# Latent attention: the result's columns in another order, turned by three wide transposes and two small products instead of eight transposes

### Which function is being tuned?

```
q_r    = einsum('bshq,hqr->bhsr', q_big, W_qr)
scores = einsum('bhsr,bhlr->bhsl', q_r, k_r)
attn   = softmax(scores, axis=-1)
ctx_c  = einsum('bhsl,bld->bhsd', attn, kv_r)     # 16 heads, 56 queries, 64 channels
```

### Which lines change?

Columns are assigned to result groups by `queries_of(c, r)`: of the first six groups, the even ones take 128 queries of heads 0 to 7 and the odd ones the same stretch of heads 8 to 15; the seventh takes the last 64 queries of both. Two neighbouring groups of `osb` (2 x 64 channels) are then one 128 x 128 block, and one transpose turns it into its place in all 128 partitions. The seventh group is turned by two ordinary products with columns of the unit matrix, one for each column half of the array. All of it goes to bank 0, and ACT takes it in one copy of 128 partitions; DVE's copy is gone.

```
-    HALVES = [[], []]
-    for c in range(QTL):
-        for r, many in ((0, 128),) if c != 3 else ((0, 64), (64, 64)):
-            e = (c * 128 + r) // GH
-            HALVES[e].append((c * 128 + r - e * GH, c, r, many))
+    LAST = QTL - 1
+
+    def queries_of(c, r):
+
+        return (c % 2 * GH + (c // 2 * 128 + r)) if c < LAST else r // 64 * GH + LAST * 64
...
-                            last = pe.matmul(sums[r:r + 64, c, :], w[t % ROUND][:, c * 128 + r:c * 128 + r + 64], val[b % 2][:, t, :],
+                            last = pe.matmul(sums[r:r + 64, c, :], w[t % ROUND][:, queries_of(c, r):queries_of(c, r) + 64], val[b % 2][:, t, :],
...
                 def turn_output(b):
                     pe.wait_ge(o_ready, b + 1)
+                    for c in range(0, LAST, 2):
+                        pe.transpose(psW[:, 0, c * 64:c * 64 + 128], osb[:, c:c + 2, :].rearrange("p c n -> p (c n)"), g.ident[:, :])
                     for e in range(2):
-                        for at, c, r, many in HALVES[e]:
-                            last = pe.transpose(psW[0:DC, e, at:at + many], osb[r:r + many, c, :], g.ident[r:r + many, r:r + many])
+                        last = pe.matmul(psW[e * 64:e * 64 + 64, 0, LAST * 64:GH], osb[:, LAST, :], g.ident[:, e * 64:e * 64 + 64],
+                                         start=True, stop=True, tile_position=(0, e * 64))
                     last.then_inc(out_turned, 1)
...
-                                    wait_from(pe, out_taken, 2 * b)
+                                    wait_from(pe, out_taken, b)
...
-                    act.copy(q[0:64, :, b * S:(b + 1) * S], psW[0:DC, 0, 0:GH].rearrange("p (j s) -> p j s", s=S)).then_inc(out_taken, 1)
+                    act.copy(q[:, :, b * S:(b + 1) * S], psW[:, 0, 0:GH].rearrange("p (j s) -> p j s", s=S)).then_inc(out_taken, 1)
...
-                def take_output(b):
-                    dve.wait_ge(out_turned, b + 1)
-                    dve.tensor_copy(q[64:128, :, b * S:(b + 1) * S], psW[0:DC, 1, 0:GH].rearrange("p (j s) -> p j s", s=S)).then_inc(out_taken, 1)
...
-                    for x in range(sum(AFTER[0]) if ahead else 0):
-                        maximum(b + 1, x)
-                    if b:
-                        take_output(b - 1)
                     if ahead:
-                        for x in range(sum(AFTER[0]), NX):
+                        for x in range(NX):
                             maximum(b + 1, x)
...
                 normalise(B - 1)
-                take_output(B - 1)
```

### What does the profiler show before the change?

How to read it: one execution, slowest core, us unless ns; L and a number is a source line. 1 busy time by engine, 2 the same in 40 slices (tenths; PEclk the granted TensorE clock), 3 DMA queues, 4 the chain that set the end, 5 groups by cost and what they waited for, 6 DMA issues and landing times. The chain is left out here.

```text
span 1665.7 us, 39706 instructions
## 1 busy us (share of the span) xinstructions
PE 1561.3 (94%) x17204; PEld 1241.4 (75%) x17216; DVE 925.8 (56%) x1680; ACT 649.0 (39%) x931; POOL 668.1 (40%) x482
## 2 busy tenths in 40 slices
PE   6898899999999998788998999999999999898998
PEld 3474688888888876676665888888888878645565
DVE  4950666666767627865555556565656253467212
ACT  3544344445444433334012444544454323144221
POOL 4415664456544100620976545644462012081101
PEclk9999899999999999998998999999999999999999
DMA  8015564644554123005023655354522030061502
GB/s 217 18 26 133 128 147 113 149 112 114 117 131 96 35 89 96 20 1 144 31 56 82 146 134 125 91 118 113 135 67 61 2 110 8 1 241 47 169 23 64
DMA packets 66413, 154.47 MB, mean 93 GB/s; under 512 B 14924, under 2 KB 44172, under 8 KB 65376
## 3 DMA queue, kind: packets, MB, share of 16 engines
q1 hardware_dynamic: 65472, 150.10, 35.9%
q0 software_dynamic: 768, 1.84, 0.4%
HBM read 87.51 MB, written 5.51 MB: 56 GB/s over the span
## 5 line engine op out<-in xcount | busy, mean ns | idle before, releaser
L1589 DVE TENSOR_REDUCE latent_psW<-latent_psW 128x1 f32<-128x500 f32 x654 | 418.1, 682 | 191.0 <-PE latent_psW L1486 190.5
L1567 ACT ACTIVATE latent_w<-latent_psS 125x896 f32<-125x896 f32 x384 | 351.9, 920 | 435.7 <-PE latent_psS L1504 432.0
L1514 PEld LDWEIGHTS latent_psO<-latent_val,latent_w 125*64 125x64 f32 x10752 | 323.7, 138 | 30.6 <-issue 17.1
L1514 PE MATMUL latent_psO<-latent_val,latent_w 125*64 125x65 f32 x10752 | 341.2, 223 | 1.7 <-issue 1.7
L1503 PE MATMUL latent_psS<-latent_qA,latent_kA 128*125 128x448 f32 x768 | 290.5, 378 | 3.9 <-DVE latent_qB L1605 2.3
L1504 PE MATMUL latent_psS<-latent_qB,latent_kB 128*125 128x448 f32 x768 | 282.3, 368 | 0.0
L1486 PE MATMUL latent_psW<-latent_kA,latent_qA 128*128 128x500 f32 x654 | 213.9, 396 | 3.7 <-DMA latent_qA<-latent_qh 1.8
L1503 PEld LDWEIGHTS latent_psS<-latent_qA,latent_kA 128*125 128x125 f32 x768 | 143.5, 187 | 32.9 <-ACT latent_w L1567 4.6
L1504 PEld LDWEIGHTS latent_psS<-latent_qB,latent_kB 128*125 128x125 f32 x768 | 143.8, 187 | 19.9
L1486 PEld LDWEIGHTS latent_psW<-latent_kA,latent_qA 128*128 128x128 f32 x654 | 124.0, 190 | 20.5 <-DVE latent_psW L1589 5.9
L935 POOL TENSOR_TENSOR latent_rawT<-latent_rawT,latent_ropeT 128x1000 f32<-128x1000 f32 x48 | 110.8, 2336 | 33.2 <-DMA latent_rawT<-in_ctx_cols 21.5
(11 more groups left out here) (398 smaller groups left out, 2228.2 us busy)
## 6 DMA issues: line engine op xcount, KB each, us to landing
latent_qA<-latent_qh SPq DMA_DIRECT2D x128, 112.0 KB, 2.5
latent_rawT<-in_ctx_cols SPq DMA_DIRECT2D x32, 375.0 KB, 4.7
latent_rawT<-in_ctx_cols SPq DMA_DIRECT2D x64, 187.5 KB, 5.6
latent_raw<-in_ctx SPq DMA_DIRECT2D x32, 375.0 KB
latent_kA<-latent_high SPq DMA_DIRECT2D x32, 375.0 KB, 3.8
latent_kB<-latent_high SPq DMA_DIRECT2D x32, 375.0 KB, 5.6
latent_kA<-latent_rawT SPq DMA_DIRECT2D x32, 375.0 KB, 5.7
experts_wgu<-in_L_gu SPq DMA_DIRECT2D x8, 1024.0 KB, 14.8
```

What stands on the lines that cost most here:

```text
L1514: last = pe.matmul(sums[r:r + 64, c, :], w[t % ROUND][:, c * 128 + r:c * 128 + r + 64], val[b % 2][:, t, :], start=(t == 0 and c == 0), st ...
L1567: act.activation(w[t % ROUND][:, :].rearrange("p (h n) -> p h n", h=2), psS[0:KP, t % 2, :, 0:GH], ACT.Exp).then_inc(exp_done, 1)
L1589: dve.tensor_reduce(bank[:, THIRD + j:THIRD + j + 1], bank[:, 0:THIRD], mybir.AxisListType.X, ALU.max).then_inc(max_ready, 1)
```

### What were the times without the change?

| what | value |
|---|---|
| median of 3 runs | 1670.12 us (1666.34 to 1670.29) |
| profiled execution, its own time | 1667.47 us |
| its span, first to last instruction | 1665.7 us |
| mean granted clock of TensorE over the span | 0.98 of full speed |
| layers 1 and 2, stretches of latent attention | about 183 to 614 us and 900 to 1334 us |

### Did it help?

Change in run time: -1.0%.

| runs | before, us | changed, us | ratio, 95% interval |
|---|---|---|---|
| first | 1669.8 (4 runs) | 1651.0 (4 runs) | 0.9895 [0.9878, 0.9911] |
| again | 1666.9 (11 runs) | 1652.4 (6 runs) | 0.9915 [0.9893, 0.9938] |

1654 us was forecast, 15.2 us less. The two measurements give 18.8 and 14.5 us.

The account below looks back on a forecast made before the run. PE, 99% busy in layers 1 and 2, was taken to bound the kernel. 30 turns at 0.48 us (14.4) plus two ends (0.8) save 15.2 us, giving 1654 us; own range 1650 to 1658, wider 1647 to 1662.

Parts of the forecast that it names:

- The bound: In layers 1 and 2 PE is busy 99%, so work taken off PE comes off the time.
- The price of the old turn: Old turn, attend to attend: 1.28 us for eight transposes, with four jumps where the array's division changes and a cold start.
- The new turn: Changed turn: entry 0.15, three transposes 0.28, exit 0.20, two products 0.17, sum 0.80 us, 0.48 less per turn.
- The late step of 0.17: Three wide transposes: the second follows the first by 0.17, the third by 0.11, as in layer 0.
- The 30 turns: 15 turns per loop in two layers, each 0.48 us shorter: 14.4 us, by the ends 1 to 20.
- the two ends: Last turn of each of the two layers, standing alone: 0.40 us less each, 0.8 together.
- What costs nothing: DVE's lost copies, ACT's wider copy, the new column order of `w` and the waits were to leave the time unchanged.
- Serial products: Rival: the turn's products run one after another, 0.44 for 0.17; only 7 us saved, 1663 us. Chance 0.08.
- an extra jump: Rival: one more jump of 0.15 between products and attend; 10.7 us saved, 1659 us. Chance 0.05.
- a gain given back: Rival: a wait, DVE's maxima or a key transfer, eats the gain; time as before, 1670 us. Chance 0.06.
- The rule on transposes: Trainium skill asks for transposes over ordinary products; by it the seventh group's products would tend to their upper bound, 0.44.
- Loads that don't hide: Rival: no weight load hides behind a record of the turn; 2.8 us per turn, 46 us slower, 1716 us. Chance 0.04.

Follow-up runs that it names:

- experiment 1: Changed kernel without the two small products of the seventh group, the three wide transposes kept: 0.9886 of the kernel before, period 26.11 us.
- experiment 5: Kernel before the change without its two 64-row transposes of the fourth group: 0.9917 of the kernel before, period 26.40 us.
- experiment 2: Changed kernel with the two products run ahead of the three transposes: one run, 1655.1 us, period 26.26 us.
- experiment 7: Changed kernel with the turn put ahead of the round's first attend step, into bank 1: 1638.3 us, 0.9831 of the kernel before; repeated, 1641.7 us, 0.9837.
- experiment 3: Changed kernel with the turned result copied by two engines, ACT partitions 0 to 63, DVE 64 to 127: 0.9914 of the kernel before, period 26.21 us.
- experiment 4: Changed kernel with its three wide transposes replaced by six ordinary products with the unit matrix: 0.9932 of the kernel before, period 26.27 us.
- 6: Changed kernel with six 64-column transposes into two banks, copied by ACT and DVE, in place of three wide ones: 0.9964 of the kernel before.

### Why was the prediction right?

- **The bound.** PE sets the pace in the latent stretches: shown by experiment 1, where 0.1 us less on PE came off the period.
- **The price of the old turn.** 1.28 with its four jumps: the pair's 0.30 was measured in experiment 5, the entry's cause in 2.
- **The new turn.** Entry 0.15, transposes 0.28, exit 0.20, products 0.17 and no cold start: each within 0.01 of the trace. The late step of 0.17 was taken from wide transposes behind a pause; here it came behind the change, and in experiment 7, behind a product in the same division, it was 0.11, so it is not the price of width.
- **The 30 turns** give 14.4 us, the two ends 0.8: the next block came 0.42 sooner at the end of layer 2, and 0.43 at that of layer 1 by PE's first records (611.74 to 613.87 before, 607.17 to 608.87 after). The sum of 15.2 lies in both intervals (14.9 to 20.4 of 1669.8 us, 10.3 to 17.8 of 1666.9).
- **What costs nothing.** The copies (experiment 3) and the waits (2) cost nothing in the loop. The new order of `w`'s columns costs nothing either: attend's load has the same mean of 138 ns in both kernels.
- **The rivals.** Serial products and an extra jump are excluded by the same turn's rows, a gain given back by the period. (The rule on transposes bears on the first rival of the list, the serial products; the prediction calls it the second.) Loads that don't hide: the load of a wide transpose lasts 0.14 and its record 0.27, and three of them start within 0.28. The rule of the Trainium skill that loads overlap running products only where the row groups differ (TensorE: Matmul & The Clock Gate, Part 3, The mechanism) does not hold here.

Two things were mis-sized, both outside the recorded sum: the second pair of products right behind attend comes 0.03 late (experiment 2), and the step of 0.05 that attend takes in flow was left out in experiment 4 and counted in experiment 7.

What is not settled is the first 18.8 us between medians. The turns account for 15.2; the second measurement gave 14.5. In the two traces the gain lies in the loops: 15.0 us less between the first and the last divisions, where 14.4 was expected, while all the rest of the span is 0.6 longer. That rest varies: over the eleven traces it is 863 to 871 us, and experiment 3, with the changed kernel's period, has a span of 1643.4 us, 7.9 shorter. The runs of one kernel spread by 3 to 12 us, and the longer ones mostly show the lower mean granted clock: of the runs of the kernel before beside experiments 5 to 7, the shortest took 1664.1 us at 0.982, the longest 1674.6 at 0.972. In experiments 5 and 7 the sum of the periods lies a few us under the interval of the ratio (9 against 11 to 17, 24 against 25.5 to 31); in 1, 3, 4 and 6, and when 7 was repeated, the interval holds it. I take the excess for scatter of the rest of the program; a cause was not shown.

### What carries over to other kernels?

On a bound TensorE, count the changes of the array's division before counting instructions: each cost about 0.1 us beyond its step here, even for a pair of half-size transposes, and the step behind it came late by another 0.03 to 0.06. Put small work where a change stands anyway, and give it the form of its neighbours. Read prices from starts, not from durations: 0.27 us records followed each other at 0.11.

### What did the hardware show that was not expected?

The first trace of the changed kernel lost time right behind its layer 1. In the first 3.4 us of the next block the granted clock was 0.54, nearly all of it at the 1.2 GHz level, where before it had been 1.00. Busy time of PE, PEld, DVE, ACT and POOL, clock, DMA share and GB/s in the two stretches, before first; the third is the same stretch in the second trace of the same changed kernel:
```profile
613.60:617.00 3.40, 3.13 (x15) 2.62 (x16) 0.00 (x0) 1.28 (x1) 0.48 (x3) 1.00 0.44 107
```
```profile
608.60:612.00 3.40, 3.13 (x8) 2.35 (x9) 0.00 (x0) 1.28 (x1) 0.48 (x3) 0.54 0.48 134
```
```profile
606.00:609.40 3.40, 3.14 (x15) 2.63 (x16) 0.00 (x0) 1.28 (x1) 0.48 (x3) 1.00 0.43 132
```
The code and PE's pause ahead of the stretch are nearly the same (0.98 us at the barrier before, 0.89 in both traces of the changed kernel), yet 8 records started in place of 15. As the second trace has all 15 at a clock of 1.00, the loss is not the change's. That such stretches fall differently from one execution to the next is one reason why whole times differ by some microseconds where the periods agree to 0.01.
